# A graph layer on one core: second layers with the weights held in the array, and the product turned back

**Trace summary.** How to read it: one execution, slowest core, us unless ns; L and a number is a source line. 1 busy time by engine, 2 the same in 40 slices (tenths; PEclk the granted TensorE clock), 3 DMA queues, 4 the chain that set the end, 5 groups by cost and what they waited for, 6 DMA issues and landing times.

```text
span 2572.7 us, 54205 instructions
## 1 busy us (share of the span) xinstructions
PE 2227.7 (87%) x16249; PEld 1677.6 (65%) x16249; DVE 1250.2 (49%) x3514; ACT 1460.3 (57%) x2586; POOL 1476.1 (57%) x1559
## 2 busy tenths in 40 slices
PE   1388888888888899999899999899998899998898
PEld 1266666666666666676666667667776677676676
DVE  2165555555554444444444444454444544545456
ACT  1255555555655555555555555555556565556667
POOL 7466666556656656555655555555556555556520
PEclk6577877778867766656777766776667867768779
DMA  4133333333333332222232232222222222223211
GB/s 100 30 72 72 67 74 70 66 73 65 65 64 55 56 58 55 53 52 52 56 55 55 57 56 54 56 56 58 55 55 57 58 56 55 58 56 59 61 47 32
DMA packets 238450, 151.31 MB, mean 59 GB/s; under 512 B 41661, under 2 KB 209230, under 8 KB 238343
## 3 DMA queue, kind: packets, MB, share of 16 engines
q0 software_dynamic: 49632, 50.92, 15.7%
q1 hardware_dynamic: 184515, 98.56, 13.9%
q10 hardware_dynamic: 4196, 0.69, 0.2%
HBM read 139.74 MB, written 9.87 MB: 58 GB/s over the span
## 4 chain that ended last, share of the span: by engine, by line
PE 53%; ACT 16%; issue 13%; another core or an unknown queue 11%; DVE 4%; DVEq 1%; DMA 1%; SPq 0%; ACTq 0%
PE ps L688 15%; PE ps L701 14%; PE ps L705 7%; PE ps L649 6%; ACT lg L935 5%; ACT lg L930 4%; PE ps L639 4%; PE ps L718 3%; ACT xe L914 3%; ACT lg L924 3%; PE ps L641 2%; PE ps L727 2%; DVE hid L1189 1%; DVEq L1211 1%
## 5 line engine op out<-in xcount | busy, mean ns | idle before, releaser
L509 POOL DMA_INDIRECT ga<-in_x_dram,srcT x1551 | 1475.1, 951 | 998.7 <-PE ps L641 376.3
L922 ACT ACTIVATE lg<-ps,bn1c 128x512 f32<-128x512 f32 x391 | 268.7, 687 | 1001.4 <-remote 600.5
L701 PE MATMUL ps<-wn,hid 128*128 128x64 f32 x3128 | 569.3, 337 | 237.3 <-DVE hid L1189 137.4
L701 PEld LDWEIGHTS ps<-wn,hid 128*128 128x128 f32 x3128 | 503.9, 243 | 277.4 <-DVE hid L1189 152.6
L1185 DVE SCALAR_TENSOR_TENSOR hid<-ps,neg_b,lg 128x512 f32<-128x512 f32 x391 | 292.8, 749 | 554.4 <-issue 274.2
L688 PE MATMUL ps<-xe,wn 64*128 64x256 f32 x1564 | 376.5, 569 | 1.5 <-DMA bw<-b_tab 1.4
L705 PE MATMUL ps<-we,hid 128*128 128x128 f32 x1564 | 350.4, 360 | 4.0 <-issue 2.9
L930 ACT ACTIVATE lg<-lg 128x768 f32<-128x768 f32 x391 | 337.5, 863 | 0.0
L935 ACT ACTIVATE lg<-lg 128x768 f32<-128x768 f32 x391 | 334.3, 855 | 0.0
L688 PE MATMUL ps<-ohT,bw 46*128 46x256 f32 x1564 | 329.5, 509 | 0.0
L705 PEld LDWEIGHTS ps<-we,hid 128*128 128x128 f32 x1564 | 284.7, 254 | 7.7 <-issue 7.1
(11 more groups left out here) (124 smaller groups left out, 1712.6 us busy)
## 6 DMA issues: line engine op xcount, KB each, us to landing
ea<-in_edge_attr_dram SPq DMA_DIRECT2D x195, 256.0 KB
stage<-in_x_dram SPq DMA_DIRECT2D x1664, 0.2 KB
ga<-in_x_dram,srcT POOLq DMA_INDIRECT x1551
bw<-b_tab SPq DMA_DIRECT2D x782, 23.0 KB
relb<-rel_tab SPq DMA_DIRECT2D x196, 64.0 KB
b_tab<-share SPq DMA_DIRECT2D x25, 250.0 KB
out_dram<-xs SPq DMA_DIRECT2D x25, 125.0 KB
xs<-in_x_dram SPq DMA_DIRECT2D x5, 500.0 KB
```

The source lines that it names most:

```text
L509: pool.indirect_dma_start(to[:, t % 2, t // 2, :], None, x, bass.IndirectOffsetOnAxis(ap=idx[:, t:t + 1], axis=0)).then_inc(done, inc)
L701: pe.matmul(hg[:, t * D:(t + 1) * D], hid[:, u % 2, t * P:(t + 1) * P], wn2[:, :], start=False, stop=False, skip_group_check=True)
L922: act.activation(lg[:, u % 2, 0:QUAD].rearrange("p (k e) -> p k e", k=2), z[:, :, 0:PAIR], ACT.Abs, bias=bn1c[:, 0:1])
```

**Timings so far.**

- measured, median of 3: 2572.34 us
- the profiled execution's own time, and its span: 2574.55 us, 2572.7 us
- busy: TensorE, ScalarE, VectorE, GpSimd: 2227.7, 1460.3, 1250.2, 1476.1 us
- mean granted clock of TensorE: 0.735 of 2.4 GHz
- chain that ended last: PE 53%, ACT 16%, issue 13%, DVE 4%

**Task.**

```python
nodes = node_state[edges].reshape(num_edges, -1)              # 200000 x 128
gates = ssp(edge_state @ We1 + be1) @ We2 + be2               # 200000 x 64
gates = gates * (1.0 - sigmoid(5.0 * (edges_distance - 3.5)))
h = ssp(nodes @ Wn1 + bn1) @ Wn2 + bn2                        # 200000 x 64
messages = h * gates
message_sum = zeros_like(node_state).at[edges[:, 1]].add(messages)
new_state = node_state + (ssp(message_sum @ Ws1 + bs1) @ Ws2 + bs2)
out = layernorm(x + new_state)
```

**Patch.** Both second layers hold the weights stationary and stream the hidden units, 256 columns at a time: one product over the whole array for the gates, two in column tiles for the messages. The results now have features on the partitions. The biases are per partition then: ScalarE copies the gates out with their bias (`gates_out`, in the place of `fill`), VectorE adds the other bias and multiplies in one instruction (`product`), TensorE turns the product back in two transposes (`turn_back`), and VectorE applies the cutoff on the way out of PSUM (`message`). A quad takes one step more from its hidden units to its window. TensorE's order in a step is now first layers, transposes, `turn_back`, `mid`, `back`, and VectorE's is new as well. After the last steps the pieces are ordered anew, the node products of the last groups use column tiles, and the last store is cut in two. The first steps' bias tables go.

```diff
-        gcut = sb("gcut", [P, 2, PAIR])
-        msg = sb("msg", [P, 2, 4, D])
+        gate = sb("gate", [P, PAIR])
+        prod = sb("prod", [P, PAIR])
+        msg = sb("msg", [P, 2, 2, 2, D])
...
-        ps_hg = [ps[:, 6, :], ps[:, 5, :]]
+        ps_hid = [ps[:, 5 + n, PAIR:2 * PAIR] for n in range(2)]
+        ps_gate = [ps[:, 5 + n, 0:PAIR] for n in range(2)]
+        ps_m = ps[:, 7, P:P + PAIR]
...
-            def mid(q, u, hg):
+            def mid(q, u, n):
                 pe.wait_ge(hid_b, q + 1)
-                pe.wait_ge(filled, q + 1)
-                for t in range(4):
-                    pe.matmul(hg[:, t * D:(t + 1) * D], hid[:, u % 2, t * P:(t + 1) * P], wn2[:, :],
-                              start=False, stop=False, skip_group_check=True)
-                gates = hg[:, PAIR:2 * PAIR].rearrange("p (k j d) -> p k j d", k=2, j=2)
+                if reached(q, 2):
+                    pe.wait_ge(prod_b, q - 1)
+                pe.matmul(ps_gate[n], we2[:, :], hid[:, u % 2, QUAD:QUAD + PAIR], start=True, stop=True)
+                for k in range(2):
+                    mm = pe.matmul(ps_hid[n][k * D:(k + 1) * D, :], wn2[:, :], hid[:, u % 2, k * PAIR:(k + 1) * PAIR],
+                                   start=True, stop=True)
+                mm.then_inc(hg_mm, 1)
+            def turn_back(q, turned=ps_m):
+                pe.wait_ge(prod_b, q + 1)
                 for j in range(2):
-                    mm = pe.matmul(gates[:, :, j, :], hid[:, u % 2, QUAD + j * P:QUAD + (j + 1) * P],
-                                   we2[:, :].rearrange("p (k d) -> p k d", k=2),
-                                   start=False, stop=(j == 1), skip_group_check=True)
-                mm.then_inc(hg_mm, 1)
+                    mm = pe.transpose(turned[:, j * P:(j + 1) * P], prod[:, j * P:(j + 1) * P], ident[:, :])
+                mm.then_inc(prod_t, 1)
             def back(q, u, sums=ps_s):
-                pe.wait_ge(oh_b, q + 1 if isinstance(q, int) and q == NQ - 1 else q + 2)
+                pe.wait_ge(oh_b, q + 1)
                 pe.wait_ge(msg_b, q + 1)
                 if reached(q, 1) and sums is ps_s:
                     pe.wait_ge(flushed, q)
                 for j in range(2):
                     for k in range(2):
-                        mm = pe.matmul(sums[k * D:(k + 1) * D, 0:W], msg[:, u % 2, 2 * k + j, :],
-                                       oh[:, u, 2 * k + j, :], start=(j == 0), stop=(j == 1))
+                        mm = pe.matmul(sums[k * D:(k + 1) * D, 0:W], msg[:, u % 2, k, j, :], oh[:, u, 2 * k + j, :],
+                                       start=(j == 0), stop=(j == 1))
                 mm.then_inc(sc_mm, 1)
...
+                        if isinstance(g, int):
+                            mm = pe.matmul(hidden_units[h * D:(h + 1) * D, c, :], ws1[:, :], sums[:, 2 * h + c, :],
+                                           start=True, stop=True, skip_group_check=True)
+                            continue
...
+                if not known or s >= 2:
+                    turn_back(s - 2)
+                if not known or 1 <= s <= NQ:
+                    mid(s - 1, (u - 1) % RING, (u - 1) % 2)
                 if not known or s >= 3:
                     back(s - 3, (u - 3) % RING)
-                if not known or 1 <= s <= NQ:
-                    mid(s - 1, (u - 1) % RING, ps_hg[(u - 1) % 2])
...
-                for s in range(TAIL0, NQ):
-                    front(s, s % ARING, group_at(s) if s < NQ - 1 else None)
-                    if TAIL0 < s < NQ - 1:
+                for s in range(TAIL0, NQ - 1):
+                    front(s, s % ARING, group_at(s))
+                    if TAIL0 < s:
                         transposes(s + 1, (s + 1) % ARING)
+                    mid(s - 1, (s - 1) % RING, (s - 1) % 2)
+                    turn_back(s - 2)
                     back(s - 3, (s - 3) % RING)
-                    mid(s - 1, (s - 1) % RING, ps_hg[(s - 1) % 2])
+                front(NQ - 1, (NQ - 1) % ARING)
+                mid(NQ - 2, (NQ - 2) % RING, (NQ - 2) % 2)
+                turn_back(NQ - 3)
+                back(NQ - 4, (NQ - 4) % RING)
+                turn_back(NQ - 2)
                 back(NQ - 3, (NQ - 3) % RING)
                 pe.wait_ge(flushed, NQ - 1 - BACK)
                 node_hidden(NG - 2, ps_h_end)
-                mid(NQ - 1, (NQ - 1) % RING, ps_hg[(NQ - 1) % 2])
+                mid(NQ - 1, (NQ - 1) % RING, (NQ - 1) % 2)
                 back(NQ - 2, (NQ - 2) % RING)
+                turn_back(NQ - 1, ps_m_end)
                 node_out(NG - 2, ps_y_end)
                 back(NQ - 1, (NQ - 1) % RING, ps_s_end)
...
-            def fill(q, hg, ring):
-                if reached(q, ring):
-                    act.wait_ge(msg_b, q - (ring - 1))
-                act.copy(hg, bsum[:, :, :, :].rearrange("p h k d -> p (h k d)")).then_inc(filled, 1)
+            def gates_out(q, n):
+                act.wait_ge(hg_mm, q + 1)
+                if reached(q, 1):
+                    act.wait_ge(prod_b, q)
+                act.activation(gate[:, :], ps_gate[n], ACT.Identity,
+                               bias=bias2[:, 1:2]).then_inc(gate_e, 1)
...
                 exps(q, u)
-                fill(q, ps_hg[u % 2], 2)
+                if not isinstance(q, int) or q >= 1:
+                    gates_out(q - 1, (u - 1) % 2)
                 logs(q, u)
...
             def one_hot(q, u):
-                if reached(q, 2):
-                    dve.wait_ge(sc_mm, q - 1)
+                if reached(q, RING):
+                    dve.wait_ge(sc_mm, q - (RING - 1))
...
-            def message(q, u, hg, scattered=sc_mm):
-                dve.wait_ge(hg_mm, q + 1)
-                dve.tensor_tensor(gcut[:, u % 2, :].rearrange("p (t d) -> p t d", d=D),
-                                  hg[:, PAIR:2 * PAIR].rearrange("p (t d) -> p t d", d=D),
-                                  cutT[:, quad_cols(q)].unsqueeze(2).broadcast_to([P, 4, D]),
-                                  ALU.mult).then_inc(gc_b, 1)
-                dve.wait_ge(gc_b, q + 1)
-                if scattered is not None:
-                    if reached(q, 2):
-                        dve.wait_ge(scattered, q - 1)
-                dve.tensor_tensor(msg[:, u % 2, :, :].rearrange("p t d -> p (t d)"), hg[:, 0:PAIR],
-                                  gcut[:, u % 2, :], ALU.mult).then_inc(msg_b, 1)
+            def product(q, n):
+                dve.wait_ge(gate_e, q + 1)
+                dve.scalar_tensor_tensor(out=prod[:, :], in0=ps_hid[n], scalar=bias2[:, 0:1], in1=gate[:, :],
+                                         op0=ALU.add, op1=ALU.mult).then_inc(prod_b, 1)
+            def message(q, u, scattered=sc_mm, turned=ps_m):
+                dve.wait_ge(prod_t, q + 1)
+                if scattered is not None and reached(q, 1):
+                    dve.wait_ge(scattered, q)
+                dve.tensor_tensor(msg[:, u % 2, :, :, :], turned.rearrange("p (j k d) -> p k j d", k=2, j=2),
+                                  cutT[:, quad_cols(q)].rearrange("p (k j) -> p k j", k=2).unsqueeze(3).broadcast_to(
+                                      [P, 2, 2, D]), ALU.mult).then_inc(msg_b, 1)
...
+                if not known or s >= 3:
+                    message(s - 3, (u - 3) % RING)
+                if not known or 1 <= s <= NQ:
+                    one_hot(s - 1, (u - 1) % RING)
+                if not known or s >= 4:
+                    if at is None or at == 0:
+                        load_places(s - 4, 1 if at is None else RING)
+                    flush(s - 4, at or 0)
+                if not known or 2 <= s <= NQ + 1:
+                    product(s - 2, (u - 2) % 2)
                 if shares is not None:
                     dve.wait_ge(z_ln, s)
@@ -1247,18 +1291,10 @@
                     node_add(node[0])
                 if not known or 1 <= s <= NQ:
                     hidden(s - 1, (u - 1) % RING)
-                if not known or 2 <= s <= NQ + 1:
-                    message(s - 2, (u - 2) % RING, ps_hg[(u - 2) % 2])
                 if node is not None:
                     node_step(*node)
                 if not known or s + 2 < NQ:
                     pick(s + 2, (u + 2) % RING)
-                if not known or 1 <= s <= NQ:
-                    one_hot(s - 1, (u - 1) % RING)
-                if not known or s >= 3:
-                    if at is None or at == 0:
-                        load_places(s - 3, 1 if at is None else RING)
-                    flush(s - 3, at or 0)
...
-                load_places(NQ - 3, 3)
-                message(NQ - 2, (NQ - 2) % RING, ps_hg[(NQ - 2) % 2])
+                message(NQ - 3, (NQ - 3) % RING)
+                one_hot(NQ - 1, (NQ - 1) % RING)
+                load_places(NQ - 4, 4)
+                flush(NQ - 4, 0)
+                product(NQ - 2, (NQ - 2) % 2)
                 hidden(NQ - 1, (NQ - 1) % RING)
-                one_hot(NQ - 1, (NQ - 1) % RING)
```

(68 more changed lines are left out.)

**Forecast.** TensorE's sequence was taken to bound nearly every step, at the full clock almost evenly with the ScalarE-VectorE loop. Some 95 us from the steps, perhaps 20 from the clock and a few at the end gave 2450 us, range 2310 to 2570.

**Outcome.** The kernel now needs 2.3% less time.

The changed kernel takes 2507.72 us (median of 10 runs, 2504.22 to 2515.73) against 2570.32 us (10 runs, 2546.03 to 2583.48): a ratio of 0.9771, 95% interval 0.9738 to 0.9804. It is faster by 2.3%, about half of what was forecast. The execution in the profile took 2509.16 us.

A forecast was written before the change was run, and what follows sets the result against it.

The forecast's parts named there:

- The cost of the second layers: TensorE's step: new second layers with two transposes back save about 0.35 us at the half clock, 0.15 us at the full.
- What the step is bound by: Nearly all 391 steps: TensorE's sequence at half clock, TensorE and the ScalarE-VectorE loop at full; saving some 95 us.
- The clock: TensorE's clock: a denser stream should hold it up a little longer, worth perhaps 20 us.
- The waits: TensorE's waits for the hidden units, 137.4 us, shrink only somewhat; the new loop takes some 3.9 us, under TensorE's 4.2.
- The end: After the last steps: the new end saves a few microseconds.
- The counter-case: New loop opens longer waits at full clock, clock falls sooner, time ends near 2620 us; chance of slower 0.12.

**Why the prediction was right in its direction and wrong in its size.**

**The cost of the second layers: right.** The prediction took the new second layers with their two transposes for 0.15 us shorter at the full clock and 0.35 us at the half one. They are 1.11 + 0.22 = 1.33 us instead of 1.53, a saving of 0.20, and at the half clock 2.06 us plus two transposes (about 0.5 us, an estimate) instead of 2.87, a saving of 0.31.

**What the step is bound by: wrong, and this is the step that failed.** It said that TensorE's own sequence bounds the kernel nearly everywhere at the half clock, and TensorE with the loop through ScalarE and VectorE at the full one, so that the saving counts in every step: some 95 us. In fact three quarters of the steps of the kernel before took no more than 6.36 us already, with a median of 6.18, and only 70 of 350 took over 6.5 us. The main cause of the small gain is a floor of 6.1 us a step set by GpSimd's gathers: TensorE's completion signals reach ScalarE, VectorE and GpSimd itself only 1.1 us behind the last of a step's four gathers (4.7 us with their gaps), and the next gathers start 0.3 us after that. At the half clock TensorE does need more for a step, 7.15 us, but it had run up to 4.7 us ahead of its held signals, and a step became long where this lead was used up: 61 of those 70 steps began with a signal less than 0.8 us late. The change could only take away what stood above the floor, 95 us in steps 16 to 366, more than half of it in steps at the half clock (it equals the forecast of 95 us by chance), and took 66 of them, 73 with all other steps; 2.1 us at the start and 5.7 us at the end were lost. The number that shows it: with the four message products left out of the kernel before, which frees TensorE of 0.9 to 1.8 us a step, the kernel took 2504.16 us, nearly the time of the changed one and 92 us less than the kernel before on that chip; with the gathers left out from the 17th quad on, the changed kernel took 1966.71 us; and with the same gathers issued eight in a row instead of four, 3035.9 us. With three gathers a quad instead of four, the time from one group of gathers to the next fell from 6.14 to 4.83 us. Why gathers hold these signals stays open.

**The clock: its direction right, its reason not shown, its worth wrong.** A denser stream was to hold the clock up a little, for some 20 us. The clock rose more than that, from 0.735 to 0.848, but TensorE's busy share fell from 87% to 77%, so that the stream was not denser in this sense; what raised the clock was not tried, and the direction is in part luck. Nor was it worth much by itself: with the four message products left out, the kernel ran at 0.638 and ended in nearly the same time. At the floor a faster TensorE only waits longer.

**The waits: underrated.** The prediction counted the new loop through logarithm, hidden units, `mid` and the copy of the gates at 3.9 us, just under TensorE's work, and expected TensorE's waits for the hidden units to shrink somewhat. They grew, from 137.4 to 171.3 us, and 124.3 us of waits for the product came with them; under the floor this hardly shows in the time. Without the gathers the changed kernel took 1966.71 us and the kernel before, with the same left out, 1926.74 us. With three gathers a quad the two took 2269.08 and 2212.09 us. So the change was a gain only in the pair with all four gathers, and the slower one in the two others, by 40 and 57 us. Which of its hand-overs, or VectorE's new order, costs these was not tried alone.

**The end: wrong in sign.** It was to save a few microseconds, and is 5.7 us longer from the last quad's first activation on ScalarE to the end, and about 5 us longer as well in the pairs without gathers and with three. The last quad has more hand-overs (gates copied, product, turn back, message) before it reaches its nodes, which is the likely reason; it was not tried.

**The counter-case**, longer waits, a lower clock and a time near 2620 us, did not come: the clock rose.

**What to carry to other kernels.**

When a step's time hardly depends on the clock granted to TensorE, TensorE isn't what bounds most steps: compare the periods of steps at either level of the clock before counting a saving (here 6.20 and 6.17 us). Where a wait ends with no instruction near it (a "remote" or unknown releaser), look for the signal's own time and for what ended a fixed time before it; here it was another engine's gather. This kernel became faster by fewer gathers, slower by longer groups of them, and hardly faster by less arithmetic; groups of fewer gathers with their number kept were not tried.

**What the runs showed of the hardware that was not expected.**

In the changed kernel TensorE's semaphore increments came up to 4.9 us behind the end of their matmuls while GpSimd issued indirect gathers of 0.95 us with 0.30 us between them, several increments then within 0.10 us of each other. They came 1.12 us (median) after the last gather of four, 1.85 us after the last of eight and 0.97 us after the last of three. Without gathers they came within 0.06 us. Signals from ScalarE to VectorE went through at once in the same stretches: a logarithm that ended at 1510.96 let `hidden` start at 1510.99. The Trainium skill, "SBUF — State Buffer", in its section on who interferes with whom, names the port pair that VectorE and GpSimd share as the only cause of contention between engines. The runs here show that GpSimd's gathers delay TensorE's signals as well, and the measurement decides; whether a port has a part in it, no run shows. Which part of a gather holds the signals stays open, but the end of its transfers is not what frees them: in the changed kernel 87% of the late signals came before the last packet of the group's transfers had ended, by a median of 0.18 us, and with eight gathers in a row they came 0.69 us (median) after it.
